# A decoder layer on eight cores: score groups issued in pairs, masks moved to GpSimd, five weight remainders moved to VectorE, and the four engine orders rewritten

## The edit

- In TensorE's list, words joined by `&` are issued as one: `MAX.7&MAX.9`, `SC.6&SC.5` and `SC.14&SC.15`. First the masks of both groups, then the products of both turn about, so that four strips stand next to each other. Other groups are issued as before.
- GpSimd clears nine score groups (0, 1, 2, 3, 4, 5, 6, 8, 10) instead of six (1, 2, 4, 5, 6, 10).
- The remainders of five weights (`w1.5`, `w2.0`, `w2.2`, `w2.3`, `w2.5`) go from GpSimd to VectorE, which then has seven; GpSimd has nine.
- The eight `FH` roundings of VectorE go to ScalarE (48 chunks instead of 40); `Y.4`, `Y.5` and `Y.8` leave ScalarE, so that VectorE reads these results from PSUM itself.
- Matmuls of zeros in the list: 56 instead of 57, of which 17 stand behind the start of `F1.0` instead of 21.
- Orders and banks differ in many places. No product is left out, and no data type changes.

```diff
-QK.14@y+1 QK.13@w QK.10@s V.1@m SC.0@t SC.1@w MAX.10@s MAX.6@t+1 SC.2@w MAX.8@s SC.3@w+2 MT.2@s+1 MAX.11@t
-MAX.7@w MAX.9@s SC.4@t PV.0@m SC.6@t SC.5@s vo.0@y SC.7@w ls.0@m MT.3@s ka.0@w PV.1@t SC.8@w BT.0@m SC.9@s
-SC.10@t SC.11@w T.2@m SC.12@s SC.13@t WO.0@m SC.14@w SC.15@s T.4@t PV.2@m XS.0@w PV.3@s PT.0@w+1 BT.1@t XO.0@y+2
...
+QK.12@m QK.14@y+1 QK.13@w QK.10@s V.1@m SC.0@t SC.1@w MAX.10@s MAX.6@t+1 SC.2@w MAX.8@s+1 SC.3@w+1 MAX.11@t
+MT.2@y+1 MAX.7@w&MAX.9@s SC.4@t PV.0@m SC.6@t&SC.5@s vo.0@y SC.7@w ls.0@m MT.3@s ka.0@w PV.1@t SC.8@w BT.0@m
+SC.9@s SC.10@t SC.11@w T.2@m SC.12@s SC.13@t WO.0@m SC.14@w&SC.15@s T.4@t PV.2@m XS.0@w PV.3@y PT.0@w+1 BT.1@t
...
-R.0 R.1 lift.0 cT.0 masks.0 w4.0 xwq.0 w1.1 w1.3 w1.4 w2.4 w1.5 w2.6 w2.2 w2.3 w1.2 w2.0 SC.1 w2.1 SC.2 SC.4
-SC.6 SC.5 SC.10 R.2 R.4 w1.0 w1.7 w2.5 R.6 R.3 R.5 TH.0 R.7 TH.1
+R.0 R.1 cT.0 w4.0 lift.0 w1.2 masks.0 w1.3 xwq.0 w1.4 w1.1 w2.4 w1.0 w2.6 w2.1 SC.2 SC.1 SC.3 SC.0 SC.4 w1.7
+SC.6 SC.5 SC.10 R.2 SC.8 R.4 R.6 R.3 R.5 TH.0 R.7 TH.1
...
+            def score_masks(n, dst):
+
+                if n not in CLEARED:
+                    for half in range(2):
+                        pe.matmul(dst[:, half, 0:2 * P].rearrange("p (c t) -> p c t", t=P), causal[:, 0, :],
+                                  ident_bf[:, :].unsqueeze(1).to_broadcast([P, 2, P]), start=True, stop=True)
+
+            def score_pass(n, dst, at):
...
+                k0, q0, w = (0, 0, S) if at == 0 else (P, P, P)
+                for half in range(2):
+                    j = 2 * (n % 2) + half
+                    r = slice(ROWS * j, ROWS * (j + 1))
+                    last = pe.matmul(blocks(dst[:, half, 0:3 * P], at == 0),
+                                     stacks[r, 1, g, b * S + k0:b * S + k0 + P],
+                                     stacks[r, 0, g, b * S + q0:b * S + q0 + w],
+                                     start=bare, stop=True, skip_group_check=not bare)
...
+            def row_groups(groups):
+
+                for name, n, b, fillers in groups:
+                    room(name, n)
+                    keep_warm(b, fillers)
+                    (max_masks if name == "MAX" else score_masks)(n, wide[b])
+                passes = {(name, n): len(max_shape(n)[0]) if name == "MAX" else 2 for name, n, _, _ in groups}
+                for at in range(max(passes.values())):
+                    for name, n, b, _ in groups:
+                        if at < passes[name, n]:
+                            last = (max_pass if name == "MAX" else score_pass)(n, wide[b], at)
+                            if at == passes[name, n] - 1:
+                                last.then_inc(full[b], 1)
```

More of the change, by code:

```diff
@@ L71 @@
 PE_ORDER = """
-T.0@w+1 QK.0@y+4 QK.3@m QK.6@s QK.1@t+1 QK.2@y QK.4@w QK.7@s+2 QK.5@y MAX.2@t MAX.0@s+2 MAX.4@w+1 T.1@m MAX.3@t
-V.0@y+1 MT.0@w MAX.5@s MAX.1@w gwo.0@y+2 kp.0@t QK.11@m bwo.0@s MT.1@w+2 QK.9@y vp.0@s+1 QK.15@w QK.8@t QK.12@m
-QK.14@y+1 QK.13@w QK.10@s V.1@m SC.0@t SC.1@w MAX.10@s MAX.6@t+1 SC.2@w MAX.8@s SC.3@w+2 MT.2@s+1 MAX.11@t
-MAX.7@w MAX.9@s SC.4@t PV.0@m SC.6@t SC.5@s vo.0@y SC.7@w ls.0@m MT.3@s ka.0@w PV.1@t SC.8@w BT.0@m SC.9@s
-SC.10@t SC.11@w T.2@m SC.12@s SC.13@t WO.0@m SC.14@w SC.15@s T.4@t PV.2@m XS.0@w PV.3@s PT.0@w+1 BT.1@t XO.0@y+2
@@ L77 @@
[L77 to L81, removed]
@@ L82 @@
-F2.28@S F1.33@w F2.29 F1.34@W F2.30 F1.35@m F2.31 F1.36@w F2.32@y F1.37@s F2.33 F2.34 F2.35 F1.38@t F1.39@s
-F2.36@S F1.40@w F2.37 F1.41@m F1.42@s F2.38 F2.39 F1.43@w F2.40@T F1.44@s F1.45@y F2.41 F1.46@w+1 F2.42 F2.43
+T.0@w+1 QK.0@y+4 QK.6@s QK.3@m QK.1@t QK.2@y QK.4@w QK.7@s+2 T.1@m QK.5@y MAX.2@t MAX.0@s+2 MAX.4@w MAX.3@t
+V.0@y+1 MT.0@w MAX.5@s+1 MAX.1@w gwo.0@y+2 kp.0@t bwo.0@s MT.1@w+1 QK.11@m QK.9@y+1 vp.0@s QK.15@w QK.8@t
+QK.12@m QK.14@y+1 QK.13@w QK.10@s V.1@m SC.0@t SC.1@w MAX.10@s MAX.6@t+1 SC.2@w MAX.8@s+1 SC.3@w+1 MAX.11@t
@@ new lines @@
+MT.2@y+1 MAX.7@w&MAX.9@s SC.4@t PV.0@m SC.6@t&SC.5@s vo.0@y SC.7@w ls.0@m MT.3@s ka.0@w PV.1@t SC.8@w BT.0@m
+SC.9@s SC.10@t SC.11@w T.2@m SC.12@s SC.13@t WO.0@m SC.14@w&SC.15@s T.4@t PV.2@m XS.0@w PV.3@y PT.0@w+1 BT.1@t
+XO.0@s+1 T.3@m+2 XT.0@t+4 WO.1@W+5 T.6@S+1 LG.0@w+5 F1.0@S T.5@y+1 F1.1@T F1.2@w+2 F1.3@m F1.4@t F2.0@y XS.1@s
+F2.1 F1.5@w F2.2 PT.1@t F1.6@T F2.3 F2.4@S XO.1@s F1.7@W F1.8@w+1 F2.5 F1.9@m F1.10@W F2.6 F1.11@t+2 GT.0@s
+T.7@w F2.7 F2.8@T+11 F2.9 F1.12@m LG.1@y F1.13@w F1.14@m F2.10 F2.11 F1.15@W F2.12@y F1.16@s F1.17@m F2.13 F2.14
@@ L84 @@
+F1.18@W F1.19@S XT.1@w F2.15 F1.20@s F2.16@m F2.17 F1.21@t F2.18 F2.19 F1.22@s F1.23@w F1.24@S F2.20@y F1.25@t
+F2.21 F1.26@W F2.22 F2.23 GT.1@w F2.24@T F2.25 F1.27@s F1.28@w F2.26 F1.29@S F1.30@s F2.27 F1.31@W F1.32@t
+F1.33@w F2.28@S F2.29 F1.34@W F2.30 F1.35@m F2.31 F1.36@w F2.32@y F2.33 F1.37@s F2.34 F2.35 F1.38@T F1.39@s
+F2.36@S F1.40@w F1.41@m F2.37 F1.42@s F2.38 F2.39 F1.43@y F2.40@T F1.44@s F1.45@m F2.41 F1.46@y F2.42 F2.43
 F1.47@m F2.44@y F2.45 F2.46 F2.47
@@ L86 @@
 ACT_ORDER = """
[L87 to L91, removed]
@@ L92 @@
-F1.25 Y.4 GT.1 F1.26 Y.5 F1.27 F1.28 F1.29 F1.30 F1.31 F1.32 F1.33 F1.34 F1.35 F1.36 F1.37 Y.8 F1.38 F1.39 F1.40
-F1.41 F1.42 F1.43 F1.44 F1.45 F1.46 F1.47
+wqk.0 tilt.0 T.0 w4.0 QK.0 QK.6 wr.0 QK.3 QK.1 cT.0 QK.2 QK.4 w1.2 QK.7 QK.5 w2.1 w1.3 T.1 w1.0 w1.1 V.0 w1.7
+w1.5 w2.4 w2.2 kp.0 w1.4 w2.6 w2.3 QK.11 QK.9 vp.0 QK.15 QK.12 QK.8 QK.14 QK.13 QK.10 SC.0 SC.1 SC.2 w2.5 V.1
+SC.3 SC.4 PV.0 SC.6 SC.5 SC.7 w2.7 w1.6 ka.0 ls.0 w2.0 PV.1 SC.8 SC.9 SC.10 T.2 SC.11 SC.12 SC.13 vo.0 SC.14 T.4
+SC.15 XS.0 PV.2 PV.3 PT.0 T.3 XT.0 T.6 F1.0 T.5 F1.1 F1.2 F1.3 F1.4 XS.1 F1.5 PT.1 F1.6 F1.7 F1.8 F1.9 F1.10
@@ L94 @@
+GT.0 T.7 Y.0 F1.11 F1.12 Y.1 F1.13 F1.14 F1.15 F1.16 F1.17 F1.18 F1.19 F1.20 XT.1 F1.21 Y.3 F1.22 F1.23 F1.24
+F1.25 F1.26 GT.1 F1.27 F1.28 F1.29 F1.30 F1.31 F1.32 F1.33 F1.34 F1.35 F1.36 F1.37 F1.38 F1.39 F1.40 F1.41 F1.42
+F1.43 F1.44 F1.45 F1.46 F1.47
 """.split()
 DVE_ORDER = """
-S.0 S.1 N.0 wqk.0 T.0 lok.0 N.1 QK.0 QK.3 QK.6 QK.1 QK.2 QK.7 QK.4 QK.5 MAX.2 MAX.0 MAX.4 MAX.3 MT.0 T.1 MAX.5
-MAX.1 gwo.0 bwo.0 MT.1 wr.0 kp.0 QK.11 QK.9 QK.15 vp.0 QK.12 QK.8 QK.14 QK.13 QK.10 MAX.10 MAX.6 MAX.8 w1.6 MT.2
@@ L98 @@
[L98 to L102, removed]
+S.0 S.1 N.0 lok.0 wqk.0 T.0 N.1 QK.0 QK.6 QK.3 QK.1 QK.2 QK.4 QK.7 QK.5 MAX.2 MAX.0 MAX.4 MAX.3 MT.0 T.1 MAX.5
@@ new lines @@
+MAX.1 gwo.0 bwo.0 MT.1 kp.0 wr.0 QK.11 QK.9 QK.15 vp.0 QK.12 QK.8 QK.13 QK.10 QK.14 MAX.10 MAX.6 MAX.8 MAX.11
+MT.2 MAX.9 MAX.7 w2.2 MT.3 w1.5 ka.0 BT.0 S.2 T.2 w2.7 WO.0 w2.5 vo.0 S.4 T.4 XS.0 w2.0 w2.3 BT.1 PT.0 S.3 XO.0
+S.6 T.3 N.6 WO.1 T.6 S.5 LG.0 T.5 F1.0 F1.1 F1.2 XS.1 F1.3 F1.4 F1.5 PT.1 F1.6 XO.1 S.7 GV.0 N.7 F1.7 F1.8 F1.9
+T.7 F1.10 F1.11 F1.12 LG.1 F1.13 F1.14 F1.15 F1.16 F1.17 Y.0 F1.18 F1.19 Y.1 w1.6 F1.20 F1.21 Y.2 F1.22 F1.23
+GV.1 F1.24 F1.25 F1.26 F1.27 Y.3 F1.28 F1.29 F1.30 Y.4 F1.31 F1.32 F1.33 Y.5 F1.34 Y.6 F1.35 Y.7 F1.36 F1.37 Y.8
@@ L103 @@
+F1.38 F1.39 F1.40 F1.41 Y.9 F1.42 F1.43 F1.44 F1.45 Y.10 F1.46 F1.47
 """.split()
 POOL_ORDER = """
-R.0 R.1 lift.0 cT.0 masks.0 w4.0 xwq.0 w1.1 w1.3 w1.4 w2.4 w1.5 w2.6 w2.2 w2.3 w1.2 w2.0 SC.1 w2.1 SC.2 SC.4
-SC.6 SC.5 SC.10 R.2 R.4 w1.0 w1.7 w2.5 R.6 R.3 R.5 TH.0 R.7 TH.1
+R.0 R.1 cT.0 w4.0 lift.0 w1.2 masks.0 w1.3 xwq.0 w1.4 w1.1 w2.4 w1.0 w2.6 w2.1 SC.2 SC.1 SC.3 SC.0 SC.4 w1.7
+SC.6 SC.5 SC.10 R.2 SC.8 R.4 R.6 R.3 R.5 TH.0 R.7 TH.1
 """.split()
@@ L118, in step @@
     return name, int(n), bank, int(fill or 0)
-PE_STEPS, ACT_STEPS, DVE_STEPS, POOL_STEPS, SP_STEPS = (
-    [step(s) for s in order] for order in (PE_ORDER, ACT_ORDER, DVE_ORDER, POOL_ORDER, SP_ORDER))
+PE_WORDS = [[step(s) for s in word.split("&")] for word in PE_ORDER]
+PE_STEPS = [s for word in PE_WORDS for s in word]
+ACT_STEPS, DVE_STEPS, POOL_STEPS, SP_STEPS = (
+    [step(s) for s in order] for order in (ACT_ORDER, DVE_ORDER, POOL_ORDER, SP_ORDER))
 BANKS = "stwmySTW"
@@ L563, in values_of, with max_shape, max_masks, max_pass @@
                 return last
-            def max_scores(n, dst):
+            def max_shape(n):
+                kind = n // 2 % 3
+                return (range(NG), P) if kind == 0 else (range(2 * kind - 2, 2 * kind), S)
+            def max_masks(n, dst):
+                gs, width = max_shape(n)
+                pe.wait_ge(causal_made, 2)
+                for half in range(2):
+                    later = dst[:, half, :].rearrange("p (g s) -> p g s", s=width)[:, :, width - P:width]
+                    pe.matmul(later, ident_bf[:, :], causal[:, 0:len(gs), :], start=True, stop=True)
+            def max_pass(n, dst, at):
                 b, kind = divmod(n // 2, 3)
                 tile = 2 * b + (kind > 0)
[L569 to L583, removed]
+                gs, width = max_shape(n)
+                g = gs[at]
+                for kind_of_rows in range(2):
+                    drained(pe, "QK", 2 * NG * b + 2 * g + kind_of_rows)
+                for half in range(2):
+                    j = 2 * (n % 2) + half
+                    r = slice(ROWS * j, ROWS * (j + 1))
```

(32 more changed lines are left out.)

## What the kernel has to compute

```python
# x: (16, 256, 128), context: (16, 64, 128), 16 heads of 8, 8 experts of 128x512x128
x = x + attention(layernorm(x))            # causal, softmax, inner layernorm, Wo
x = x + cross_attention(layernorm(x), ctx) # one head, biases
x = x + experts(layernorm(x))              # all 8 experts computed, 1.5-entmax gates

def attention(x):
    qk = einsum('bthd,bshd->bhts', x @ Wq.T, x @ Wk.T * D ** -0.5)
    attn = softmax(where(tril, qk, -inf))
    return layernorm(attn applied to x @ Wv.T, gamma, beta) @ Wo.T

def experts(x):
    gates = entmax15(x @ Wr + br)
    h = relu(einsum('td,edf->etf', x, W1) + b1)
    y = einsum('etf,efd->etd', h, W2) + b2
    return einsum('etd,te->td', y, gates)
```

## The kernel as it stood

| what | us |
|---|---|
| time, median of 3 (119.41 to 122.28) | 119.59 |
| the profiled execution, its own time | 119.21 |
| span of its slowest core (cores: 116.4 to 117.5) | 117.5 |
| TensorE matmuls busy | 110.2 (94%) |
| VectorE busy | 87.3 (74%) |
| ScalarE busy | 81.3 (69%) |
| GpSimd busy | 47.3 (40%) |
| GpSimd, one remainder of a weight (14 of them) | 1.27 to 1.28 |
| VectorE, one remainder of a weight (2 of them) | 0.68 and 0.75 |
| GpSimd, one group cleared of its future keys (6 of them) | 0.72 |
| VectorE, one rounding of a chunk (8 of them) | 0.29 to 0.43 |

### One profiled run, no edit

One profiled execution on the slowest core, in us unless ns is written; L12 is line 12 of the kernel. 1 busy time (PEld: TensorE's weight loads), 2 busy tenths in 40 slices (PEclk: granted clock), 3 DMA queues, 4 the chain that ended last, 5 costly groups with the idle time before them and its releaser, 6 DMA issues.

```text
span 117.5 us, 2598 instructions; the slowest of 8 cores (116.4 to 117.5 us)
## 1 busy us (share of the span) xinstructions
PE 110.2 (94%) x825; PEld 83.0 (71%) x825; DVE 87.3 (74%) x228; ACT 81.3 (69%) x184; POOL 47.3 (40%) x89
## 2 busy tenths in 40 slices
PE   5989999989899999998999899999999999999980
PEld 1239565776556666666569699999988888888970
DVE  1198799996997225645879679978977789799882
ACT  2377509989724849923217979689989768999850
POOL 7260972799994403193323762038810000000000
PEclk9999999999999999999999999999999999999999
DMA  2999996000000000000000000461003610000011
GB/s 48 229 245 314 317 342 240 2 6 3 6 2 1 3 8 0 0 0 6 0 0 0 0 0 6 128 204 29 8 0 115 205 37 0 0 0 6 3 44 45
DMA packets 4519, 7.63 MB, mean 65 GB/s; under 512 B 633, under 2 KB 3226, under 8 KB 4506
## 3 DMA queue, kind: packets, MB, share of 16 engines
q1 hardware_dynamic: 4216, 7.34, 21.2%
q10 hardware_dynamic: 290, 0.13, 0.5%
HBM read 5.08 MB, written 0.26 MB: 45 GB/s over the span
## 4 chain that ended last, share of the span: by engine, by line
PE 65%; DVE 15%; ACT 9%; DMA 4%; issue 3%; POOL 1%; ACTq 0%; DVEq 0%
PE psum L509 8%; PE psum L513 7%; PE psum L510 7%; PE psum L771 6%; DVE negmax L1085 6%; PE psum L769 6%; PE psum L768 6%; PE psum L631 5%; PE psum L794 4%; DMA x_t<-x 4%; PE psum L608 4%; PE psum L533 3%; PE psum L601 2%; ACT prob L890 2%; ACT h_f L943 2%
## 5 line engine op out<-in xcount | busy, mean ns | idle before, releaser
L942 ACT ACTIVATE h_hi<-psum,par 128x256 fp32r<-128x256 f32 (+1 forms) x40 | 22.1, 552 | 7.7 <-PE psum L513 4.0
L943 ACT ACTIVATE h_f<-psum,par 128x256 f32<-128x256 f32 (+1 forms) x48 | 26.3, 561 | 0.6 <-PE psum L513 0.6
L1158 DVE TENSOR_TENSOR h_lo<-h_f,h_hi 128x256 fp32r<-128x256 f32 (+1 forms) x48 | 23.2, 509 | 4.3 <-ACT h_f L943 3.4
L794 PE MATMUL psum<-idle_bf 128*128 128x512 bf16 x59 | 20.4, 430 | 2.3 <-DVE idle_bf L975 1.2
L509 PE MATMUL psum<-f_t,w_lo 128*128 128x256 f32 (+1 forms) x48 | 16.6, 346 | 0.0
L771 PE MATMUL psum<-h_lo,w_hi 128*128 128x256 f32 (+1 forms) x48 | 15.6, 324 | 0.2 <-DVE h_lo L1158 0.2
L1085 DVE TENSOR_REDUCE negmax<-psum 128x4 f32<-128x1024 f32 (+1 forms) x12 | 14.1, 1216 | 2.1 <-PE psum L581 2.1
L768 PE MATMUL psum<-h_hi,w_lo 128*128 128x256 f32 (+1 forms) x48 | 15.6, 325 | 0.0
L890 ACT ACTIVATE prob<-psum 128x768 f32<-128x768 f32 x16 | 12.5, 817 | 4.3 <-PE psum L608 4.2
L769 PE MATMUL psum<-h_hi,w_hi 128*128 128x256 f32 (+1 forms) x48 | 15.3, 318 | 0.0
L510 PE MATMUL psum<-f_t,w_hi 128*128 128x256 f32 (+1 forms) x48 | 15.3, 318 | 0.0
(11 more groups left out here) (210 smaller groups left out, 233.0 us busy)
## 6 DMA issues: line engine op xcount, KB each, us to landing
w_in<-w SPq DMA_DIRECT2D x8, 512.0 KB, 11.5
gate_b<-gT SPq DMA_DIRECT2D x16, 128.0 KB, 2.4
par<-params SPq DMA_DIRECT2D x1, 411.0 KB, 5.4
x_t<-x SPq DMA_DIRECT2D x1, 256.0 KB, 4.5
out<-acc SPq DMA_DIRECT2D x2, 128.0 KB, 1.7
par<-params ACTq DMA_DIRECT2D x1, 128.0 KB, 4.7
c_t<-ctx_t SPq DMA_DIRECT2D x1, 64.0 KB, 5.7
stacks<-nm SPq DMA_DIRECT2D x4, 8.0 KB
```

The costliest lines, as they stand in the source:

```text
L794: pe.matmul(one[b], idle_bf[:, 0:P], idle_bf[:, :], start=True, stop=True)
L942: act.activation(h_hi[:, c % HB, t], src, ACT.Relu, bias=bias).then_inc(hhi_made[True], 1)
L943: act.activation(h_f[:, c % HB, t], src, ACT.Relu, bias=bias).then_inc(free[BANK["F1", c]], 1)
L1158: dve.tensor_tensor(h_lo[:, c % HB, t], h_f[:, c % HB, t], h_hi[:, c % HB, t], ALU.subtract)\
```

## Forecast, written ahead of the run

The prediction took TensorE to bound both the scores and the experts. From 119.6 us it took 1.2 us gained among the scores and added 0.2 us lost among the experts: 118.6 us, range 117.3 to 119.9 us.

## On the chip

New time over old: 0.9889, so faster.

The changed kernel takes 118.18 us (median of 20 runs, 117.52 to 119.97) against 119.44 us for the kernel before (20 runs): a ratio of 0.9889, with a 95% interval of 0.9865 to 0.9913, or 1.3 us less. A ratio leaves out the slow executions of both kernels (over 1.5% above the fastest of the same kernel, or with one die drawn out at a lower clock), while a time in us is the median of all, so that a ratio can differ a little from the quotient of two times.

The account below looks back on a forecast made before the run.

Parts of the forecast that it names:

- TensorE bounds the scores: Among the scores: TensorE sets the pace, busy for 8.95 of 9 us.
- what is taken off it there is gained: Among the scores: time taken from TensorE is gained; moves between other engines count only if one falls behind.
- Three groups without masks: Among the scores: three more groups lose their masks on TensorE, 0.33 us each, 1.0 us gained.
- The pairs: Among the scores: SC.14 with SC.15 and MAX.7 with MAX.9 save 0.2 to 0.3 us each, 0.5 us together.
- the pair that already had no masks: Among the scores: SC.6 with SC.5 already ran as eight products in 0.46 us, so pairing gives next to nothing.
- One matmul of zeros less: On TensorE: one matmul of zeros fewer gains 0.2 us.
- of 1.7 us at most, 1.2 us will reach the end: Masks, pairs and zeros: 1.7 us at most, counted as 1.2 us because of waits for VectorE, exponentials or GpSimd's clearing.
- ScalarE's eight more roundings: Among the experts: eight more roundings, less three results, bring ScalarE close to TensorE's pace; 0.2 us lost.
- four fewer matmuls of zeros: Behind the start of the experts: four fewer matmuls of zeros fill waits rather than cost time.

## Afterwards

### Why the prediction was nearly right, and in which step it was wrong

The prediction was 118.6 us and the time came out at 118.18 us, a ratio of 0.9889 (0.9865 to 0.9913) to the kernel before. The main cause is work taken off TensorE where TensorE sets the pace, in the attention scores: with the three pairs issued singly and the masks of the three newly cleared groups put back, and all else of the change kept, the kernel took 119.92 us, a ratio of 1.0028 (0.9979 to 1.0077) to the kernel before. On cores at full clock this moved the last sum from 112.95 to 114.0 us, against 114.5 before: two thirds of the 1.55 us gained there. The rest does not show in the time of the slowest core; in the profiled execution that was a core at 118.2 us, 1.6 us above the median, which had started late (see the start, below).

That the number came so close is in part luck, as misses on both sides cancelled. Pairs and masks gave 1.0 us in place of 1.2 us; the orders of ScalarE and VectorE among the scores gave 0.15 us, and some 0.25 us there stay open; the experts gave 0.4 us where 0.2 us were to be lost; and 0.3 us were lost on the way to the logits, where nothing was expected.

- **TensorE bounds the scores, and what is taken off it there is gained.** Right. From the first score product to the last weighted value the work took 24.9 us before (8.3 + 16.6), 23.5 us after (7.4 + 16.1), and 24.4 us with pairs and masks undone (7.9 + 16.5). So 1.0 of the 1.4 us gained there are pairs and masks. Two rivals were tried. Putting two weight roundings of ScalarE back between the exponentials cost 0.1 to 0.2 us in the stretch to the weighted values (7.5 us against 7.4), although the chain of waits ran through them; doing this and moving a remainder of VectorE between the maxima, on top of pairs and masks undone, cost 0.15 us (8.05 against 7.9). The kernel before had 8.3 us, and these last 0.25 us were not taken apart.
- **Three groups without masks give 3 x 0.33 = 1.0 us.** Right mechanism, sized too high: with the masks alone put back the two stretches grew by 0.2 and 0.3 us, 0.5 us together, and the ratio was 0.9938. The size came from the masks of another group. Those of these three held the chain before for 0.23, 0.22 and 0.33 us, 0.8 us together, and the first stand ahead of an exponential on which the chain then hangs, so they are not paid in full; the third ones, among the weighted values, are.
- **The pairs give 0.5 us together, and the pair that already had no masks gives nothing.** Nearly right: 0.4 us in the two stretches when they alone were undone (7.7 + 16.2 against 7.4 + 16.1 us), and 0.4 us when the masks were back as well. The eight products of a pair take 0.38 us in the chain of waits, as four take in a single group (0.37 and 0.39). The Trainium skill, in "TensorE: Matmul & The Clock Gate", part 3 on packing small matmuls, says that matmuls in different row groups of the array run at the same time; by that, a pair should cost one group's time, and the trace agrees. What counts is that the products stand next to each other: where the kernel before had two groups without masks in a row, issued singly, their eight products took 0.39 us. After the last pair TensorE waited 0.30 us for VectorE's residual, which took most of that pair's gain.
- **One matmul of zeros less gives 0.2 us; of 1.7 us at most, 1.2 us will reach the end.** The total is close, 1.0 us for pairs and masks. The fast end of the sum was not reached in part for the reason that the prediction gave, that other engines' waits take up a part. The term of the matmul of zeros does not exist: 13 of the 57 in the list before and 11 of the 56 after stand on steps of the second expert product, where none is issued, so that 44 were issued before and 45 after.
- **ScalarE's eight more roundings cost 0.2 us among the experts, and four fewer matmuls of zeros fill waits rather than cost time.** This step failed, in its sign. ScalarE's load did rise, from 17.00 to 17.96 us of 20, with TensorE busy all 20, and it did not become the limit. The stretch from the first F2 product to the last fell from 49.6 to 49.1 us, while the way to it grew from 3.7 to 3.9 us. With only the matmuls of zeros put back as before, and all roundings left on ScalarE, the two took 49.7 and 3.7 us, which are the times of the kernel before. So the roundings, orders and banks together moved it by less than 0.1 us, and the matmuls of zeros made the whole gain. They stood in TensorE's way: not four but two fewer are issued there (6 for 8), and 0.4 us is two times 0.2 us. Each takes 0.2 us of TensorE wherever it has no idle time, and before the change it was busy for 19.96 of 20 us. With the experts' old lists under the new front the end came 0.8 us later, 0.4 us more than that, because TensorE then waited 0.50 us for VectorE, which had the eight roundings and one more weight remainder there; the kernel before has no such wait.
- **Not foreseen: 0.3 us lost between the weighted values and the logits.** The kernel has 19 matmuls of zeros there, where it had 14, and on core 1 they stand in the chain of waits, with 3.7 of the 4.9 us from 53.8 to 58.7 us (0.45 + 0.86 + 1.08 + 0.23 + 1.08), where the chain before ran through VectorE and ScalarE. The trace of core 1 after:

```profile
54.44 0.86 PE psum L819 x4
55.30 0.22 PE psum L536 x2
55.52 1.08 PE psum L819 x5
...
57.66 1.08 PE psum L819 x5
```

  All kernels with the new front show the 8.4 us, the one with the old lists 8.1. It was not tried with fewer zeros there, so this cause is argued, not shown.
- **Not foreseen: the start.** VectorE's step that waits for the small load `max_col` was moved ahead of the query weights, so that the first query product starts at 9.15 us instead of 8.35. With this step put back it started at 8.0 us, and the end came 0.15 us earlier: TensorE is not what limits the stretch up to the first score product, which begins at 27.3 us in both kernels. But a core where the load is late enough pays: on cores 0 and 2 of the changed kernel TensorE stood idle for 2.79 and 3.01 us until this step was done, its clock then fell to half, and they ended some 2 us after the others. The profiled executions of three other kernels with the step moved each have one such core, idle for 2.08 to 3.03 us and with a span of 118.2 to 118.5 us. Of the changed kernel's 20 executions, 9 took 119.03 to 119.97 us, with one or two cores at 117.3 to 118.2 us, and the other 11 took 117.52 to 118.21 us, with no core above 116.5 us. Of the 20 of the kernel before beside it, one stood out, with 122.28 us. Only one of the nine was profiled, so for the others this cause is not shown; and of the kernel before, another 20 executions had five of 122.19 to 124.97 us, of which there is no trace.
- **The remainders moved to VectorE** were in no term of the sum. With pairs and clearing added to the old lists, where GpSimd made all its remainders, the kernel took 126.68 us (ratio 1.0622), and even its undisturbed cores had won only 0.1 us in the two stretches of the scores. GpSimd was free only at 32 us, the weighted values waited for it (8.6 us to them, against 8.3 before), and on two cores a remainder of VectorE was held for 4.48 and 4.50 us. So the main cause needs new lists beside it. That the five remainders are what had to go was not tried by itself.

### What to carry to other kernels

Where TensorE has no idle time in a stretch, count the instructions that leave it, one at a time, and look what follows each: those ahead of an exponential or a residual pay in part. The matmuls that keep it warm are work too, 0.2 us each here, and are to be counted wherever the stretch is full, in the trace and not in the list, as a list may name some that are never issued. Before work is shifted to GpSimd, look at what it is doing at that moment and which two-operand instructions of VectorE fall beside it.
